# Routing in 18 slots, and a second expert product that holds W2 still

## The chip, the cores and the metric

One core of one Trainium2 chip runs the whole program. The metric is device time in microseconds (us), the time of one execution of the kernel; lower is better. Several executions are timed and the median is given.

## The reference, cut to what matters

Input `x` has 32 images of 16x16 pixels with 64 channels: 8192 tokens of 64 numbers. A layer of windowed attention with a 3x3 convolution beside it is followed by a mixture of eight experts, of which each token uses two.

```python
x = x + conv_ref(ln_c(x), ...)        # attention in 8x8 windows, 8 heads; local 3x3 conv; w_out
t = to_tokens(x)
t = t + ffn_ref(ln_t(t), Wg, bg, W1, b1, W2, b2)

def ffn_ref(x, Wg, bg, W1, b1, W2, b2):          # 8192 x 64
    top_w, top_i = top_k(xf @ Wg + bg, 2)
    w_dense = sum(one_hot(top_i, 8) * softmax(top_w)[..., None], axis=1)
    for e in range(8):
        h = gelu(xf @ W1[e] + b1[e], approximate=False)      # 256 hidden
        out = out + w_dense[:, e:e+1] * (h @ W2[e] + b2[e])
```

## The kernel before, in words

**Attention.** The 8192 tokens are 64 tiles of 128 (`NT`), four tiles to a group (`TG`), so 16 groups (`NG`). Every engine runs its own `body(g)` over groups; within a group, `u` counts the four tiles, and 4*g + u is called a slot. In each slot TensorE (PE) makes the scores (line 1335: eight products with outputs on two column halves), VectorE (DVE) takes maximum, difference and sum (lines 1016 to 1027), ScalarE (ACT) the exponential (744), GpSimd (POOL) normalises (`pn`, 604), PE transposes (1418) and multiplies by values (1429), ACT evicts. Once a group PE runs the convolution (1356) and the output product (1397), ACT evicts it with its bias (`ys`, 777), PE turns it back (1383), and DVE adds the residual and takes the statistics of the second layer norm (1046 to 1051). Every engine takes its instructions strictly in the order in which they are written; semaphores link the engines.

**Routing.** Tokens are routed in batches (`BATCH`, line 97): seven of two groups, then two of one group. A batch's steps are written into slots by hand: `stats_slot(b)` is the slot in which its statistics are ready, and `PLANS[b]` gives for each step the number of slots after it: `norm` (layer norm on POOL, `token_norm`, 541), `halves` and `low` (split to float16, ACT 651 and POOL 576, or DVE for late batches), `turned` (PE transpositions), `xs` (ACT eviction, 666), `gate` and `gate_out` (gate product and its eviction, 673), `logits`, `top`, `index`, `classes` (DVE), `tanh` (ACT), `ranks` and `ranks_out` (positions within a class by PE, 1302, evicted by ACT, 687), `weights`, `place` (DVE, 965), `send` (POOL, 582 to 590). A class is a pair of experts; there are 28 (`CLS`). `send` writes one tile's rows by an indirect DMA to the place of their class in DRAM (`rows_hbm`). In POOL's `body` (594) the order within a slot is: the slot's `pn`, part of the next first layer norm, then the due `norm`, `low` and `send`.

**After attention.** DVE computes from the counts which rows each block holds (1131 to 1149), PE turns that table (1450), DVE copies it (1151). SP waits until all sends have landed and loads rows (458 to 471).

**Blocks.** There are 91 (`BLOCKS`): 28 with a fixed pair of experts, 63 with a pair from the table, whose weights DVE copies to a ring of 21 records (`wcur`, 267; `take_weights`, 1158). A block is 128 rows and two experts. PE's loop (1487) does for each j: `ffn1(j)` (1458, eight float16 products, line 1467), `rows_t(j + 2)` (1452, a transposition), `ffn2(j - 1)` (1471): a bias product (1477), then four float32 products (1481), with the activations `hh` still (128 columns) and W2 moving (64 columns). The profile counts a float32 product as two instructions. ACT evicts the transposed rows (806) and makes four GELUs (817), each released by its own half of `ffn1`; each quarter of `ffn2` waits for its own GELU. DVE's `combine(j)` (1171) adds the two experts' outputs with their weights and the residual, POOL stores by an indirect DMA (620 to 626), in four lanes.

Of the kernel before, what the change touches and what calls it, by code (L numbers as in the profile page):

```python
# [61 lines left out]
def real(g):  # L62

    return 0 <= g < NG
# [32 lines left out]
BATCH = [(2 * b, 2) for b in range(NG // 2 - 1)] + [(NG - 2, 1), (NG - 1, 1)]  # L97
NB = len(BATCH)
LATE = NG // 2 - 3
WINDOWS = 3  # L100


def stats_slot(b):
# [8 lines left out]
PLANS = {b: STEADY for b in range(2)}  # L112
PLANS[2] = dict(STEADY, send=(29, 30, 30, 31, 31, 32, 32, 33))
PLANS[3] = dict(STEADY, classes=(22, 22), tanh=23, weights=24, ranks=23, ranks_out=23, place=24, send=(25, 25, 26, 26, 27, 27, 28, 28))
PLANS[4] = dict(norm=(1, 2, 3), halves=(5, 6, 7, 8), low=(6, 8), turned=13, xs=14, gate=15, gate_out=15, logits=16, top=(16, 16),
                index=(17, 17), classes=(18, 18), tanh=19, weights=19, ranks=19, ranks_out=19, place=20, send=(20, 20, 21, 21, 22, 22, 23, 23))
PLANS[5] = dict(norm=(1, 1, 1), halves=(2, 3, 4, 5), low=(4, 6), turned=8, xs=8, gate=9, gate_out=9, logits=10, top=(10, 11),
                index=(11, 11), classes=(12, 12), tanh=13, weights=13, ranks=13, ranks_out=14, place=14, send=(15, 15, 15, 16, 16, 16, 17, 17))
PLANS[6] = dict(norm=(1, 1, 1), halves=(2, 2, 3, 3), low=(3, 4), turned=5, xs=5, gate=6, gate_out=6, logits=6, top=(6, 6),
                index=(7, 7), classes=(7, 7), tanh=8, weights=8, ranks=8, ranks_out=9, place=9, send=(10, 10, 11, 11, 12, 12, 13, 13))  # L120
PLANS[7] = dict(norm=(1, 1, 1), halves=(2, 2), low=(3,), turned=4, xs=4, gate=5, gate_out=5, logits=5, top=(5,),
                index=(5,), classes=(6, 6), tanh=6, weights=6, ranks=7, ranks_out=7, place=7, send=(9, 9, 9, 9))
PLANS[8] = dict(norm=(1, 1, 1), halves=(2, 2), low=(2,), turned=3, xs=3, gate=3, gate_out=3, logits=3, top=(4,),
                index=(4,), classes=(4, 4), tanh=4, weights=4, ranks=5, ranks_out=5, place=5, send=(6, 6, 6, 6))
# [24 lines left out]
def program(nc, x, w_q, w_k, w_v, w_local, b_local, w_out, b_out, wg, bg, w1, b2, w2b1, cst, cst16, rows_hbm, out):  # L149
    ctx = ExitStack()  # L150
    with ctx:
# [104 lines left out]
        def records(flat, first, count):  # L256
# [10 lines left out]
        wcur = (records(x_sb[:].rearrange("p t c -> p (t c)"), 0, 4) + records(zf, xt0 + 3 * C, 2) + records(af, 2 * 4 * P, 3)  # L267
                + records(bd[:].rearrange("p b t k j -> p (b t k j)"), 0, 2) + records(rowb[:].rearrange("p t r -> p (t r)"), 0, 10))
# [104 lines left out]
        ffn2_done = sem("ffn2_done")  # L373
        comb_step = sem("comb_step")
# [21 lines left out]
        def rank_words(b):  # L396
            n = TG * BATCH[b][1] + 1
            return turn[XT][:, P:P + n * CLS] if b < WINDOWS else turn[X16][:, 0:n * CLS]

        hidb = [[banks[0], banks[1]], [banks[5], banks[6]]]  # L400
        xtb = [banks[2], banks[3]]
        outb = [banks[4], banks[7]]
# [71 lines left out]
        def _(pool):  # L474
# [119 lines left out]
            def body(g):  # L594
                nn = sh(g, 2)
                for u in range(TG):
                    t, v = tile(g, u)
# [13 lines left out]
                    for b, k in due("norm", g, u):  # L611
                        token_norm(b, k)
                    for b, k in due("low", g, u):
                        if b < LATE:
                            low_half(groups(b)[k])
                    for b, k in due("send", g, u):
                        send(b, k)
# [15 lines left out]
        def _(act):  # L633
# [82 lines left out]
            def body(g):  # L716
                nxt = sh(g, 1)
                for u in range(TG):
                    if real(nxt):
                        if u == 1:  # L720

                            wait(act, x16_done, at(nxt, 1, 1))
                            wait(act, conv_done, at(nxt, 1, -1))
                            if is_step(nxt, 0):
                                act.wait_ge(zeroed, 1)
                            b = nxt % 2
                            src = half(turn[X16])
                            nc.scalar.copy(xsp[:, b, :, 1:1 + HI, 2:2 + WI],
                                           src.rearrange("p (m y c) -> p m y c", m=IG, y=HI)).then_inc(xsp_ready, 1)
                        if u in (2, 3):  # L730
# [59 lines left out]
                    for b, k in due("xs", g, u):  # L790
                        second_xs(b)
                    for b, k in due("gate_out", g, u):
                        gate_out(b)
# [4 lines left out]
                    for b, k in due("ranks_out", g, u):  # L798
                        ranks_out(b)
            steps(body, -1, LAST)  # L800

            def rows_t(j):

                wait(act, xt3_done, j + 1)
                wait(act, hid_done, 2 * (j - 2))
# [725 lines left out]
```

## Time and profile before

| | |
|---|---|
| median of 3 runs | 582.71 us (574.51, 582.71, 585.08) |
| the profiled execution's own time | 574.51 us |
| its span, first to last instruction | 572.4 us |
| busy: PE, PEld, DVE, ACT, POOL | 469.4, 352.2, 376.9, 345.6, 313.6 us |
| granted PE clock, mean | 0.897 of 2.4 GHz |

PE is the matmul unit, PEld its weight loads, SP the engine that issues plain DMAs. Times in the profile are microseconds from the span's start unless marked ns. "<-PE bank L1467" behind a row says that the engine sat idle before this instruction and what ended that. Matmuls are pipelined: a duration runs from start to modelled end, so the distance of two starts is what an instruction costs PE. Some matmul records can be missing.

### The profile page before, as it was taken

What the parts mean: (1) busy time and instruction counts of PE and PEld (TensorE: products, weight loads), DVE (VectorE), ACT (ScalarE), POOL (GpSimd) and SP (SyncE); (2) the same over time, 40 slices, a digit from 0 to 9 for tenths busy, and PEclk for the clock granted to TensorE, in tenths of its full rate; (3) what the DMA queues carried; (4) which work ended last, traced back from release to release, by engine and by line L of the source; (5) the groups of instructions that cost most, each with busy time, mean ns of one, the idle gap of its engine ahead of it and who ended that gap; (6) DMA issues with size and microseconds to landing.
All of it is one profiled execution on the core that took longest, in us unless ns stands there. A gap on an engine that the chain in (4) does not pass through costs nothing.

```text
span 572.4 us, 12901 instructions
## 1 busy us (share of the span) xinstructions
PE 469.4 (82%) x4081; PEld 352.2 (62%) x4081; DVE 376.9 (66%) x1283; ACT 345.6 (60%) x940; POOL 313.6 (55%) x484
## 2 busy tenths in 40 slices
PE   5999898999999999989797621109998999998881
PEld 5466565666566665656464311009887888898881
DVE  5898988776778789797699546514555555345450
ACT  3566776886968769677465320207676676557660
POOL 4043346546474556877637777752555555445552
PEclk9999999999999999999798765556999989569897
DMA  8628000000000000000000011112222222212200
GB/s 245 139 64 178 2 1 0 3 1 2 1 2 2 2 2 15 12 21 15 11 15 30 30 38 43 46 56 58 56 51 53 54 56 54 56 34 62 57 13 0
DMA packets 36169, 22.58 MB, mean 39 GB/s; under 512 B 13536, under 2 KB 33755, under 8 KB 36104
## 3 DMA queue, kind: packets, MB, share of 16 engines
q1 hardware_dynamic: 30312, 14.77, 11.0%
q0 software_dynamic: 4960, 6.72, 3.6%
q8 instruction: 33, 0.54, 0.4%
q10 hardware_dynamic: 832, 0.28, 0.2%
q14 instruction: 32, 0.26, 0.2%
HBM read 12.94 MB, written 9.27 MB: 39 GB/s over the span
## 4 chain that ended last, share of the span: by engine, by line
PE 51%; issue 16%; DVE 13%; POOL 10%; ACT 6%; DMA 1%; SPq 0%; POOLq 0%; ACTq 0%; DVEq 0%
PE bank L1481 17%; PE bank L1467 8%; PE bank L1335 5%; POOL rows_hbm L590 5%; PE bank L1429 4%; PE bank L1397 3%; DVE mx L1016 3%; PE bank L1418 2%; PE bank L1262 2%; PE bank L1356 2%; POOL pn L604 2%; DVE sm L1024 2%; DVE sc L1019 1%; PE bank L1456 1%; DVE bd L1038 1%
## 5 line engine op out<-in xcount | busy, mean ns | idle before, releaser
L604 POOL TENSOR_TENSOR pn<-pe_,rs 128x256 f32<-128x256 f32 x128 | 77.7, 627 | 133.1 <-DVE rs L1027 124.6
L626 POOL DMA_INDIRECT out<-zs x91 | 91.2, 1002 | 90.4 <-DVE zs L1179 57.6
L1176 DVE SCALAR_TENSOR_TENSOR zs<-bank,zs 128x64 f32<-128x64 f32 x91 | 25.6, 281 | 79.5 <-PE bank L1481 57.9
L590 POOL DMA_INDIRECT rows_hbm<-rowb,posu x64 | 64.2, 1003 | 18.9 <-issue 17.7
L1335 PE MATMUL bank<-bd,aa 128*64 128x128 f32 x1024 | 70.9, 281 | 0.5 <-ACT aa L737 0.5
L1429 PE MATMUL bank<-pt,bt 128*128 128x256 f32 x256 | 67.8, 388 | 3.5 <-ACT zs L757 3.5
L744 ACT ACTIVATE pe_<-sc 128x512 f32<-128x512 f32 x64 | 40.5, 634 | 47.1 <-DVE sc L1019 46.9
L1335 PEld LDWEIGHTS bank<-bd,aa 128*64 128x64 f32 x1024 | 55.5, 138 | 19.1 <-issue 12.7
L1016 DVE TENSOR_REDUCE mx<-bank 128x8 f32<-128x512 f32 x64 | 43.7, 683 | 25.6 <-PE bank L1335 25.0
L1429 PEld LDWEIGHTS bank<-pt,bt 128*128 128x128 f32 x256 | 44.7, 195 | 7.2 <-ACT pt L752 3.7
L817 ACT ACTIVATE aa<-bank,rowb 128x128 f32<-128x128 f32 x120 | 37.1, 387 | 16.0 <-PE bank L1467 15.4
L1019 DVE TENSOR_TENSOR sc<-bank,mx 128x512 f32<-128x512 f32 x64 | 44.2, 691 | 2.2
L737 ACT ACTIVATE aa<-bank 128x512 f32<-128x512 f32 x64 | 35.1, 600 | 15.0 <-PE bank L1262 15.0
L1024 DVE TENSOR_REDUCE sm<-pe_ 128x8 f32<-128x512 f32 x64 | 43.2, 674 | 0.0
L1418 PE MATMUL bank<-ident,pn 128*128 128x128 f32 x256 | 40.1, 280 | 3.6 <-POOL pn L604 3.3
L806 ACT COPY zs<-bank 128x128 f16<-128x128 f16 x91 | 26.0, 286 | 27.8 <-PE bank L1456 27.6
L752 ACT COPY pt<-bank 128x512 f32<-128x512 f32 x64 | 36.9, 576 | 8.5 <-PE bank L1418 8.5
L817 ACT ACTIVATE aa<-bank,wrec 128x128 f32<-128x128 f32 x112 | 34.5, 397 | 12.1 <-PE bank L1467 11.5
L757 ACT COPY zs<-bank 128x512 f32<-128x512 f32 x64 | 37.9, 592 | 5.3 <-PE bank L1429 3.4
L1418 PEld LDWEIGHTS bank<-ident,pn 128*128 128x128 f32 x256 | 28.8, 142 | 17.3 <-issue 10.5
L659 ACT ACTIVATE rowb<-rowb,nm,rstd 128x64 f16<-128x64 f32 x64 | 27.0, 446 | 18.0 <-POOL nm L574 18.0
L1481 PE MATMUL bank<-rowb,aa 128*128 128x64 f32 x240 | 35.7, 292 | 2.0 <-ACT aa L817 1.4
(245 smaller groups left out, 1088.7 us busy)
## 6 DMA issues: line engine op xcount, KB each, us to landing
zs<-rows_hbm SPq DMA_DIRECT2D x91, 66.0 KB
wloc<-in_L_conv_w_local SPq DMA_DIRECT2D x2, 1152.0 KB, 9.1
rows_hbm<-zrow SPq DMA_DIRECT2D x1, 1914.0 KB, 14.5
x_sb<-in_x SPq DMA_DIRECT2D x3, 512.0 KB, 9.8
out<-zs POOLq DMA_INDIRECT x91
wloc<-in_L_ffn_W SPq DMA_DIRECT2D x2, 512.0 KB, 6.3
rows_hbm<-rowb,posu POOLq DMA_INDIRECT x64
wrec<-in_w2b SPq DMA_DIRECT2D x1, 520.0 KB, 5.1
```

What stands on the lines that cost most here:

```text
L590: nc.gpsimd.indirect_dma_start(out=rows_hbm, out_offset=bass.IndirectOffsetOnAxis(ap=posu[:, t:t + 1], axis=0), in_=rowb[:, t], in_offset= ...
L604: ins = nc.gpsimd.tensor_tensor(pn[:, v % 2, :].rearrange("p (a y k c) -> p a k y c", a=PAIRS, k=2, c=WSZ)[:, :, k], pe_[:, v % 2].rearran ...
L626: nc.gpsimd.indirect_dma_start(out=out, out_offset=bass.IndirectOffsetOnAxis(ap=idx_j, axis=0), in_=ob[:, j % LANES], in_offset=None, boun ...
L817: nc.scalar.activation(hh[:, j % 2, q], hidb[j % 2][x][:, k * P:(k + 1) * P], ACT.Gelu, scale=1.0 / (XS * WS), bias=weights_of(j)[:, x, R_ ...
L1016: nc.vector.tensor_reduce(mx[:, v % 2], src, axis=AX.X, op=ALU.max).then_inc(mx_ready, 1)
L1019: nc.vector.tensor_tensor(sc[:, v % 2], src, mx[:, v % 2].unsqueeze(2).broadcast_to([P, HEADS, WT]), ALU.subtract).then_inc(sub_ready, 1)
L1024: nc.vector.reduce_sum(sm[:, v % 2], pe_[:, v % 2], axis=AX.X).then_inc(sum_ready, 1)
L1335: last = nc.tensor.matmul(dots[v % 2][w * WT:(w + 1) * WT, pr * P:(pr + 1) * P], aa[:, b, pr, w * TG * WT + v * WT:w * TG * WT + (v + 1) * ...
L1418: last = nc.tensor.transpose(ptb[:, pr * P:(pr + 1) * P], pn[:, v % 2, pr * P:(pr + 1) * P], ident[:])
L1429: last = nc.tensor.matmul(zo[:, :, :, w, :], bt[:, t % 2, 2 * v + w], pt[:, v % 2, :, w * WT:(w + 1) * WT], start=True, stop=True)
L1467: last = nc.tensor.matmul(hidb[j % 2][x][:, k * P:(k + 1) * P], w1c, xtt[:, j % 3], start=(h == 0), stop=(h == 1))
L1481: last = nc.tensor.matmul(o[:, x * C:(x + 1) * C], hh[:, j % 2, q], weights_of(j)[:, x, R_W2 + k * C:R_W2 + (k + 1) * C], start=False, sto ...
```

## The change

Routing: batches are eight of two groups; the plan is denser (a steady batch sends in slots 18 to 25 after its statistics); on POOL `norm`, `low` and `send` stand ahead of the slot's `pn`; for the first five batches `xs` and `gate_out` stand at the start of ACT's slot; for the first four `ranks` and `ranks_out` stand with the transposition `X16`, in the same bank. Blocks: both experts' hidden values share a bank; the second product holds W2 still (64 columns each, expert x on column half x) and moves the activations; ACT (even blocks) or DVE (odd) evicts the result to `ysb`; a product with the identity turns it back and adds it to the bias product. A new step `back` follows one iteration later; `combine` waits for it. The table's transposition moves into the loop, to its third iteration. The ring has 25 records. Cut to its core:

```diff
-BATCH = [(2 * b, 2) for b in range(NG // 2 - 1)] + [(NG - 2, 1), (NG - 1, 1)]
+BATCH = [(2 * b, 2) for b in range(NG // 2)]
-STEADY = dict(norm=(1, 2, 3), halves=(5, 6, 7, 8), low=(6, 8), turned=13, xs=14, gate=17, gate_out=18, logits=20, top=(21, 21),
-              index=(21, 22), classes=(22, 23), tanh=24, weights=25, ranks=25, ranks_out=26, place=29,
-              send=(29, 30, 31, 32, 33, 34, 35, 36))
...
+STEADY = dict(norm=(1, 2, 3), halves=(4, 5, 6, 7), low=(6, 8), turned=9, xs=10, gate=10, gate_out=11, logits=11, top=(12, 12),
+              index=(13, 13), classes=(13, 14), tanh=15, ranks=15, ranks_out=15, weights=16, place=17,
+              send=(18, 19, 20, 21, 22, 23, 24, 25))
+PLANS = {b: STEADY for b in range(3)}
+PLANS[3] = dict(STEADY, send=(18, 19, 20, 20, 21, 21, 22, 22))
+PLANS[4] = dict(STEADY, top=(12, 12), index=(12, 12), classes=(13, 13), tanh=14, ranks=14, ranks_out=14, weights=15, place=15,
+                send=(16, 16, 17, 17, 18, 18, 18, 18))
+PLANS[5] = dict(norm=(2, 2, 3), halves=(4, 4, 5, 5), low=(5, 6), turned=7, xs=7, gate=8, gate_out=8, logits=9, top=(10, 10),
+                index=(10, 10), classes=(10, 10), tanh=12, ranks=12, ranks_out=12, weights=13, place=13, send=(18,) * 8)
+PLANS[6] = dict(norm=(2, 2, 2), halves=(6, 6, 7, 7), low=(7, 8), turned=9, xs=9, gate=10, gate_out=10, logits=10, top=(11, 11),
+                index=(11, 11), classes=(11, 11), tanh=12, ranks=12, ranks_out=12, weights=13, place=13, send=(14,) * 8)
+PLANS[7] = dict(norm=(1, 1, 1), halves=(2, 2, 3, 3), low=(3, 4), turned=4, xs=5, gate=5, gate_out=5, logits=5, top=(6, 6),
+                index=(6, 6), classes=(6, 6), tanh=7, ranks=7, ranks_out=7, weights=7, place=7, send=(8,) * 8)
 @block.scalar
-            for j in range(BLOCKS):
-                wait(act, ffn2_done, j - 1)
-                for q in range(4):
-                    if q == 2 and j + 2 < BLOCKS:
-                        rows_t(j + 2)
-                    x, k = q // 2, q % 2
-                    wait(act, hid_done, 2 * j + x + 1)
-                    nc.scalar.activation(hh[:, j % 2, q], hidb[j % 2][x][:, k * P:(k + 1) * P], ACT.Gelu, ...)
+            for j in range(BLOCKS + 1):
+                if j < BLOCKS:
+                    wait(act, ffn2_done, j - 1)
+                    wait(act, hid_done, j + 1)
+                    for q in range(4):
+                        if q == 2 and j + 2 < BLOCKS:
+                            rows_t(j + 2)
+                        x, k = q // 2, q % 2
+                        nc.scalar.activation(hh[:, j % 2, q], hidb[j % 2][:, q * P:(q + 1) * P], ACT.Gelu, ...)
+                if j % 2 == 1:
+                    wait(act, ffn2_done, j)
+                    wait(act, out_done, j - 2)
+                    nc.scalar.copy(ysb[:, 0], yb[0][:, 0:P]).then_inc(ysb_ready[0], 1)
 @block.vector
-            for j in range(BLOCKS):
-                combine(j)
-                while taken < 2 * DYN and taken * BLOCKS < (j + 3) * 2 * DYN:
+            for j in range(1, BLOCKS + 2):
+                if j % 2 == 0 and j <= BLOCKS:
+                    wait(dve, ffn2_done, j)
+                    wait(dve, out_done, j - 2)
+                    nc.vector.tensor_copy(ysb[:, 1], yb[1][:, 0:P]).then_inc(ysb_ready[1], 1)
+                if j > 1:
+                    combine(j - 2)
+                if j == 2:
+                    dve.wait_ge(tb_done, 1)
+                    nc.vector.tensor_copy(tbu[:], outb[1][0:3, 4 * P - DYN - 1:4 * P]).then_inc(table_ready, 1)
+                    dve.wait_ge(table_ready, 1)
+                while j > 1 and taken < 2 * DYN and taken * (BLOCKS - 5) < (j + 1) * 2 * DYN:
 @block.tensor
             def ffn2(j):
+                wait(pe, ysb_ready[j % 2], j // 2)
+                wait(pe, gelu_ready, 4 * j + 4)
+                for k in range(2):
+                    for x in range(2):
+                        last = nc.tensor.matmul(yb[j % 2][x * C:(x + 1) * C, 0:P], weights_of(j)[:, x, R_W2 + k * C:R_W2 + (k + 1) * C],
+                                                hh[:, j % 2, 2 * x + k], start=(k == 0), stop=(k == 1), skip_group_check=True)
+                last.then_inc(ffn2_done, 1)
+            def back(j):
                 wait(pe, comb_ready, j - 1)
                 if j == 1:
                     pe.wait_ge(table_ready, 1)
+                wait(pe, ysb_ready[j % 2], j // 2 + 1)
                 o = outb[j % 2][:, 0:2 * C]
                 nc.tensor.matmul(o, seq16[:, 1], weights_of(j)[:, :, R_B2:REC].bitcast(F16), start=True, stop=False, ...)
-                for q in range(4):
-                    x, k = q // 2, q % 2
-                    wait(pe, gelu_ready, 4 * j + q + 1)
-                    last = nc.tensor.matmul(o[:, x * C:(x + 1) * C], hh[:, j % 2, q], weights_of(j)[:, x, R_W2 + k * C:R_W2 + (k + 1) * C],
-                                            start=False, stop=(k == 1), skip_group_check=True)
-                last.then_inc(ffn2_done, 1)
+                nc.tensor.matmul(o, ysb[:, j % 2], ident[:], start=False, stop=True, skip_group_check=True).then_inc(out_done, 1)
-            for j in range(BLOCKS + 1):
+            for j in range(BLOCKS + 2):
                 if j < BLOCKS:
                     ffn1(j)
                 if j + 2 < BLOCKS:
                     rows_t(j + 2)
-                if j > 0:
+                if 0 < j <= BLOCKS:
                     ffn2(j - 1)
+                if j > 1:
+                    back(j - 2)
+                if j == 2:
+                    pe.wait_ge(tb_ready, 1)
+                    nc.tensor.transpose(outb[1][0:3, 4 * P - DYN - 1:4 * P], tb[0:DYN + 1, 0:3], ident[...]).then_inc(tb_done, 1)
```

## Rows read from the trace of the kernel before

**Rows 1.** Span and mean granted clock of the one core.

```profile
core 0: 572.4 us, clock 0.897
```

**Rows 2.** Windows: length, busy us (instructions) of PE, PEld, DVE, ACT, POOL; clock, DMA share, GB/s.

```profile
108.00:211.00 103.00, 102.50 (x837) 66.03 (x834) 79.13 (x202) 80.11 (x175) 57.48 (x116) 1.00 0.01 2
...
314.70:386.20 71.50, 17.29 (x107) 10.49 (x106) 32.94 (x213) 12.94 (x37) 51.47 (x81) 0.57 0.13 42
...
396.90:489.10 92.20, 82.97 (x931) 78.98 (x930) 49.54 (x171) 64.36 (x254) 50.81 (x51) 0.98 0.21 53
...
489.10:509.50 20.40, 20.40 (x137) 20.14 (x135) 8.25 (x29) 10.66 (x42) 8.08 (x8) 0.50 0.17 44
```

**Rows 3.** Timeline of ACT: the eviction that closes a group's attention (start, duration, instruction).

```profile
158.91 0.69 ACT L777 ACTIVATE ys<-bank,ybias 128x512 f32<-128x512 f32 x1
...
211.01 0.69 ACT L777 ACTIVATE ys<-bank,ybias 128x512 f32<-128x512 f32 x1
...
310.49 0.70 ACT L777 ACTIVATE ys<-bank,ybias 128x512 f32<-128x512 f32 x1
...
328.64 0.69 ACT L777 ACTIVATE ys<-bank,ybias 128x512 f32<-128x512 f32 x1 [3.78 <-issue]
```

**Rows 4.** Timeline: last normalised attention tile, then a layer norm that stands in front of ACT.

```profile
313.53 1.21 POOL L604 TENSOR_TENSOR pn<-pe_,rs 128x256 f32<-128x256 f32 x2
...
314.68 0.38 POOL L551 TENSOR_TENSOR vp<-st 128x8 f32<-128x8 f32 x1
...
319.66 1.43 ACT L659 ACTIVATE rowb<-rowb,nm,rstd 128x64 f16<-128x64 f32 x4 [5.44 <-POOL nm L574]
```

**Rows 5.** Line 590 after 314.7 us (ns min/median/max, first and last start); then the timeline.

```profile
L590 POOL DMA_INDIRECT rows_hbm<-rowb,posu x41: 967/972/1202, 320.2 to 380.6; - x41
...
380.63 0.97 POOL L590 DMA_INDIRECT rows_hbm<-rowb,posu  x1 [0.30 <-issue]
...
383.63 11.04 SPq L471 DMA_DIRECT2D zs<-rows_hbm  x13
```

**Rows 6.** Timeline: one batch's routing, from its layer norm to its positions.

```profile
357.99 0.20 POOL L574 TENSOR_TENSOR nm<-vp,rstd 128x4 f32<-128x4 f32 x1
...
370.32 0.17 DVE L977 CAST posu<-pos 128x4 uint32<-128x4 f32 x1
```

**Rows 7.** Timeline of PE in one block at the full clock.

```profile
399.73 0.22 PE L1477 MATMUL bank<-wrec,seq 128*128 128x128 f16 x1
...
400.68 0.61 PE L1467 MATMUL bank<-zs,wrec 128*128 128x128 f16 x8
...
401.18 0.22 PE L1477 MATMUL bank<-wrec,seq 128*128 128x128 f16 x1
```

**Rows 8.** Waits in the block stage: us in total, times, longest.

```profile
ACT aa L817 <- PE bank L1467: 43.8, 35, 2.3
```

**Rows 9.** Timeline of PE in attention, the third and fourth cut by short windows.

```profile
117.36 0.60 PE L1418 MATMUL bank<-ident,pn 128*128 128x128 f32 x4
...
117.80 1.03 PE L1429 MATMUL bank<-pt,bt 128*128 128x256 f32 x4
...
118.76 0.33 PE L1335 MATMUL bank<-bd,aa 128*64 128x128 f32 x2
...
118.76 0.66 PE L1335 MATMUL bank<-bd,aa 128*64 128x128 f32 x8
```

**Rows 10.** Timeline: a late GELU between two blocks.

```profile
413.63 0.61 PE L1467 MATMUL bank<-zs,wrec 128*128 128x128 f16 x8
...
414.69 0.62 ACT L817 ACTIVATE aa<-bank,wrec 128x128 f32<-128x128 f32 x2 [1.95 <-PE bank L1467]
...
415.11 1.37 PE L1481 MATMUL bank<-wrec,aa 128*128 128x64 f32 x8 [0.34 <-ACT aa L817]
...
416.32 0.61 PE L1467 MATMUL bank<-zs,wrec 128*128 128x128 f16 x8
```

**Rows 11.** Lines by form in the block stage: an eviction of 128x128 by ACT.

```profile
L806 ACT COPY zs<-bank 128x128 f16<-128x128 f16 x90 | 25.7, 286 | 11.3 <-PE bank L1456 11.2
```

More of the change, by code:

```diff
@@ L112 @@
[L112 to L124, printed above, removed]
+STEADY = dict(norm=(1, 2, 3), halves=(4, 5, 6, 7), low=(6, 8), turned=9, xs=10, gate=10, gate_out=11, logits=11, top=(12, 12),
+              index=(13, 13), classes=(13, 14), tanh=15, ranks=15, ranks_out=15, weights=16, place=17,
+              send=(18, 19, 20, 21, 22, 23, 24, 25))
@@ L373, in program @@
         ffn2_done = sem("ffn2_done")
+        ysb_ready = [sem(f"ysb_ready{i}") for i in range(2)]
+        out_done = sem("out_done")
         comb_step = sem("comb_step")
@@ L596, in body @@
                 for u in range(TG):
+                    for b, k in due("norm", g, u):
+                        token_norm(b, k)
+                    for b, k in due("low", g, u):
+                        if b < LATE:
+                            low_half(groups(b)[k])
+                    for b, k in due("send", g, u):
+                        send(b, k)
                     t, v = tile(g, u)
@@ L610, in body @@
                             normalise(nn, u)
[L611 to L617, printed above, removed]
             steps(body, 0, LAST)
@@ L718, in body @@
                 for u in range(TG):
+                    for b, k in due("xs", g, u):
+                        if b <= 4:
+                            second_xs(b)
+                    for b, k in due("gate_out", g, u):
+                        if b <= 4:
+                            gate_out(b)
                     if real(nxt):
@@ L729, in body @@
                                            src.rearrange("p (m y c) -> p m y c", m=IG, y=HI)).then_inc(xsp_ready, 1)
+                            for b_, k in due("ranks_out", g, u):
+                                ranks_out(b_)
                         if u in (2, 3):
@@ L790, in body @@
                     for b, k in due("xs", g, u):
-                        second_xs(b)
+                        if b > 4:
+                            second_xs(b)
                     for b, k in due("gate_out", g, u):
-                        gate_out(b)
+                        if b > 4:
+                            gate_out(b)
                     for b, k in due("halves", g, u):
@@ L804, in rows_t @@
                 wait(act, xt3_done, j + 1)
-                wait(act, hid_done, 2 * (j - 2))
+                wait(act, hid_done, j - 2)
                 nc.scalar.copy(xtt[:, j % 3], half(xtb[j % 2])[:, 0:P]).then_inc(xt3_ready, 1)
@@ L1173, in combine @@
                 row = xr[:, j % SLOTS]
-                wait(dve, ffn2_done, j + 1)
+                wait(dve, out_done, j + 1)
                 wait(dve, stored[j % LANES], 16 * (j // LANES))
@@ L1272, in window_read @@
                         wait(pe, gate_out_ready, b + 1)
-                    if b < WINDOWS and 4 * g - 1 <= stats_slot(b) + PLANS[b]["ranks"] <= 4 * g + 2:
-                        wait(pe, rank_ready, b + 1)
             def second_xt(b, g):
@@ L1306, in ranks @@
                 wait(pe, rank_ready, b)
-                if b < WINDOWS:
-                    wait(pe, x1_ready, at(sh(g, -2), 2, 2))
-                else:
-                    wait(pe, a_ready, PAIRS * NG)
+                wait(pe, a_ready, min(at(sh(g, 1), PAIRS, 0), PAIRS * NG))
                 if b == 0:
@@ L1358, in body @@
                             last.then_inc(conv_done, 1)
+                        for b, k in due("ranks", g, u):
+                            if b < 4:
+                                ranks(b, g)
                         if real(nxt):
@@ L1372, in body @@
                             do_a(nxt, 0)
+                            for b, k in due("ranks", g, 1):
+                                wait(pe, rank_ready, b + 1)
                             do_a(nxt, 1)
@@ L1466, in ffn1 @@
                         w1c = weights_of(j)[:, x, 0:R_W2].bitcast(F16)[:, h * HID + k * P:h * HID + (k + 1) * P]
-                        last = nc.tensor.matmul(hidb[j % 2][x][:, k * P:(k + 1) * P], w1c, xtt[:, j % 3], start=(h == 0), stop=(h == 1))
-                    if k == 1:
-                        last.then_inc(hid_done, 1)
+                        last = nc.tensor.matmul(hidb[j % 2][:, q * P:(q + 1) * P], w1c, xtt[:, j % 3], start=(h == 0), stop=(h == 1))
+                last.then_inc(hid_done, 1)
             def ffn2(j):
+                wait(pe, ysb_ready[j % 2], j // 2)
[6 more added lines that the diff above has]
+            def back(j):
                 wait(pe, comb_ready, j - 1)
```

34 lines of the change are left out of this document (17 added, 17 removed).

## The prediction

> **What bounds the kernel now.** I read the span first (572.4 us [rows 1]; the execution took 574.51, so 2.1 lie around it), then busy time by stage, then what ends the waits of each stage. Three stages have three different limits.
>
> Attention runs until 314.7 us. There TensorE (PE) is busy 102.50 of 103.00 us in the window that holds six groups [rows 2]: 17.1 us a group, and nothing off PE shortens it. One eviction closes each group; from the seventh to the tenth they stand (211.01 − 158.91) / 3 = 17.4 us apart, from the tenth to the fifteenth (310.49 − 211.01) / 5 = 19.9 [rows 3]. So the later groups lose 2.5 us each. In that stretch GpSimd (POOL) also sends routed rows, and a layer norm of the second half stands in one piece on POOL: its first instruction starts at 314.68, and ACT, whose next instruction in order needs the result, has idled 5.44 us when it goes on at 319.66 [rows 4].
>
> The tail, 314.7 to 386.2, is POOL's: it is busy 51.47 of 71.50 us, PE 17.29, and PE's clock is granted at 0.57 [rows 2]. After the last normalised attention tile (ends at 313.53 + 1.21 = 314.74 [rows 4]) there are still 41 of the 64 sends to come, from 320.2 to 380.6 [rows 5]. Without two layer norms of some 4.6 us that lie between them this is (60.4 − 9.2) / 40 = 1.28 us from send to send: 0.97 of the instruction and 0.30 idle [rows 5]. The last send ends at 381.60, and SP issues the first row load at 383.63 [rows 5]. Positions were there long before: the last batch has them at 370.49 [rows 6].
>
> The block stage starts at 386. A block undisturbed at the full clock takes PE 401.18 − 399.73 = 1.45 us: 0.95 for bias and second product, 0.50 for the first product and a transposition [rows 7]. But in the stretch 396.9 to 489.1, ACT's 254 instructions, five a block, make 51 blocks in 92.2 us: 1.81 each [rows 2]. So 0.36 of each is lost in waits, chiefly GELUs that come late (ACT waited 43.8 us for PE, 35 times [rows 8]). From 489.1 to 509.5 the clock was 0.50 (1.2 GHz) although PE was busy 20.40 of 20.40 us [rows 2]; with 18 products a block its 137 products are 7.6 blocks, 2.7 us each.
>
> **Sends and routing.** The plan puts a batch's sends 11 slots earlier (18 to 25 after its statistics, from 29 to 36). Counted by slots, batches 0 to 3 and four sends of batch 4 come before the last attention tile, so 28 sends stay behind it instead of 41. The price is paid in attention: eight groups with a send per slot instead of five. POOL has room (57.48 us busy in six groups [rows 2] is 9.6 a group; four sends add 5.1, together 14.7 of 17.4), and sends fill the gap ahead of a normalisation as before. I take 18.4 us for each of groups 8 to 15, between 17.4 and 19.9 [rows 3]. The layer norm of batch 5 is now spread over two slots, with its halves two slots behind it, so the lump in attention goes. Group 15 then closes at 158.9 + 8 × 18.4 = 306, 4 us earlier; the bounds are 12 earlier and 8 later.
>
> The tail from the last normalised tile on, in POOL's order: layer norm of batch 6, 4.7 (314.7 to 319.4 in rows 4, before ACT's wait ends), and four sends, 5.1; these lie beside the rest of attention, which now takes about 11.5 us: the eviction came 328.64 − 314.74 = 13.9 after the tile [rows 3, 4], less some 5 of the stall that goes, plus transposition and residual. Then the layer norm of batch 7, 4.7 (now at 16.2), the sends of batch 5, 8 × 1.28 = 10.2 (26.4). Note what is queued here: batch 5's positions are ready early, but its sends stand behind batch 7's norm, as POOL goes in order. Batch 6's positions now wait in DVE's order behind batch 7's halves: about 29, so POOL waits 2.5 us; 10.2 more (39). Batch 7 has eight tiles where the last had four. Four take 370.49 − 357.99 = 12.5 us from norm to positions [rows 6]; eight take at most twice that with some DVE work for batch 6 between, 22 by my estimate: 38, hidden. The last eight sends end at 49.3, against 381.60 − 314.74 = 66.9 before. That is 17.6 less; with the 4 of attention **−22 us**. Bounds: no waits for positions, 47 and attention 12 earlier, −32; both batches in series (16 + 22 + 22 + 10 = 70) and attention no faster, +3. The table's transposition, moved behind the first blocks, costs nothing: it ended before the sends did.
>
> **The second product.** Each block drops four float32 products with 64 moving columns (0.95 with the bias [rows 7], so 0.89) and gets four with W2 held still, 128 moving columns and outputs on two column halves, then one identity product of 128x128. The form with two halves runs in attention: two instructions start together, and short windows show 0.33 us for one pair and 0.66 for four pairs from start to last end [rows 9], so a pair costs 0.11. Four products are eight instructions, four pairs: 0.44 if everything around them overlaps, 0.66 if the start and end of the mode do not. I take 0.66, since the row has other work before and after it as the block has. If the halves did not overlap, 0.88 + 0.22. The identity product is two instructions; single ones of this shape stand (117.80 − 117.36) / 4 = 0.11 apart [rows 9]: 0.22. With the bias, 0.06: 0.66 + 0.22 + 0.06 = 0.94 against 0.95. **0 us** of 91 blocks; bounds (0.72 − 0.95) × 91 = −21 and (1.16 − 0.95) × 91 = +19.
>
> The Trainium skill ("TensorEngine Tiling (Array Packing)", Performance Considerations) recommends this swap of still and moving side with column tiling for 64 columns and promises two-fold; by that the product would cost 0.45. The same page (Key Properties) says that a change of tiling mode drains the engine, and by that the pairs' 0.22 above 0.44 stays in each block. The row of the pairs shows more of the second than of the first.
>
> **New waits.** The product now waits for all four GELUs of its block at once, and the GELUs for all of the first product; before, each quarter waited for its own. First product starts at 0, ends at 0.61 [rows 7]; ACT's busy time is 64.36 / 51 = 1.26 a block [rows 2]; with 0.1 for the signals the product may start at 1.97. PE's order reaches it at 1.45 + 0.50 = 1.95. So the slack is nil; before, the first quarter's GELU took 0.42 to release it (414.69 to 415.11 [rows 10]) and had about 1 us of slack. Where a GELU is late, this slack hid part of it: ACT idled 1.95, and the two first products stand 2.69 apart instead of 1.45, 1.24 lost [rows 10]. All of it shows now: 0.7 more, for some 25 of the 35 waits [rows 8] at the full clock, is at most 17; if the lateness begins on PE itself, it is 0. I take **+6**. Each block also gets an eviction of about 0.29 [rows 11] to SBUF, alternately on ACT and DVE: 0.14 more a block, ACT 1.26 to 1.40, DVE 49.54 / 51 = 0.97 to 1.1, both under 1.45. The identity product comes an iteration later, so the eviction has about half a microsecond to spare on ACT, and one more stage drains at the end: **+1.5**.
>
> **Sum.** 574.5 − 22 + 0 + 6 + 1.5 = 560 on the profiled execution's time. That execution is the fastest of three; the median is 8 higher, and the trace shows the kind of thing that can differ: a stretch at half clock like that of 489 us costs 20.4 × (1 − 1.45 / 2.7) = 9.4. I add half of the 8: **564 us**. Its own range is 549 to 574.
>
> **Rivals.** (a) The column halves come at half the price, without the 0.22: −20 us, 544. For it: the pairs start together. Against it: the 0.66 for four pairs. The skill's two-fold rule, named above, is this case. 0.12. (b) The tail does not get shorter, because batch 7's eight tiles and batch 6 go through DVE in series behind the norm: 70 instead of 49, 564 + 18 = 582, no change. For it: every batch's chain crosses four engines in order. Against it: POOL has 16 sends to do meanwhile. 0.20. (c) Slower: the evictions and GELUs become the limit of the block loop. At the full clock a block then waits for ACT, 1.40 plus the signals both ways, about 0.4 us, at each block that ACT evicts and the next one. From +0.25 a block it eats the tail's gain; at +0.4, 36 us, and with (b)'s half, it ends at 564 + 36 = 600. For it: no slack by the sum above, ACT's order holds the eviction between two blocks' GELUs. Against it: ACT at 1.40 of 1.45. 0.12. A sentence from the skill that speaks against the change is this one, same page (PSUM Bottleneck): tiling speeds up the products, not the eviction, which may become the limit; here it would mean (c). The forecast holds 0.56.
>
> **Chances.** A measurement of this kernel tells about 2% from no change: 571 and 594. Faster: the forecast but for its edge, and (a): 0.66. Within 2%: (b) and that edge, 0.22. Slower: (c), 0.12. Range 543 to 584: it leaves out most of (c) and the half of (a) below.
>
> **What would show it.** Right: 28 sends after the last normalised tile; last send about 20 us earlier after it; the clock low at the first blocks as before; undisturbed blocks at 1.45 us, eight instructions of the second product in about 0.66; ACT and DVE busier by 0.14 a block. Wrong: undisturbed blocks near 1.25 (a) or above 1.7 (c); POOL idle in the tail for more than 5 us between sends (b); groups 8 to 15 over 19.9 us apart.

## The result and the profile after

The kernel after takes 560.66 us (median of 12 runs, 556.95 to 565.55); the kernel before, run beside it, 581.26. The ratio is 0.973 with a 95% interval of 0.967 to 0.979: faster. Ratios, here and below, compare only the fast executions of the two kernels, so this one is not the quotient of the medians (0.965). The forecast was 564 us, 543 to 584. The profiled execution took 559.30 us; before, it was 574.51. All lines in this section are of the kernel after.

Span and granted clock (before: 0.897 [rows 1]), then windows: length, busy us (instructions) of PE, PEld, DVE, ACT, POOL; clock, DMA share, GB/s.

```profile
core 0: 556.8 us, clock 0.936
```

```profile
312.80:360.50 47.70, 11.32 (x88) 8.05 (x87) 25.70 (x157) 11.82 (x30) 35.86 (x55) 0.59 0.12 39
360.50:372.90 12.40, 7.11 (x55) 5.47 (x56) 0.84 (x4) 5.89 (x19) 0.00 (x0) 0.50 0.30 71
...
441.10:546.90 105.80, 86.98 (x1103) 69.48 (x1099) 62.88 (x215) 74.11 (x300) 56.56 (x58) 1.00 0.18 47
...
371.50:544.00 172.50, 144.69 (x1776) 115.74 (x1775) 101.78 (x351) 120.31 (x485) 87.08 (x88) 0.97 0.19 47
```

The first line is the tail from the last normalised tile to the last send: 47.7 us, 66.9 before. The last line is the block stage between the bias products of the first and the last block: 172.5 us, clock 0.97. The same stretch before, 388.2 to 559.4, took 171.2 us at 0.89. So the whole gain lies ahead of the blocks, and yet TensorE's clock in the blocks is higher than before. From 441.1 to 546.9 it did not fall once; before, it fell for 20.4 us at 489.1 [rows 2].

Timelines of ACT and POOL: the evictions that close groups 7, 15 and 16 (as rows 3); the last normalised tile and the last send, with the summary line of the sends behind that tile (as rows 4 and 5).

```profile
160.64 0.69 ACT L786 ACTIVATE ys<-bank,ybias 128x512 f32<-128x512 f32 x1
...
309.00 0.69 ACT L786 ACTIVATE ys<-bank,ybias 128x512 f32<-128x512 f32 x1
...
318.92 0.69 ACT L786 ACTIVATE ys<-bank,ybias 128x512 f32<-128x512 f32 x1 [1.67 <-PE bank L1420]
```

```profile
311.60 1.21 POOL L612 TENSOR_TENSOR pn<-pe_,rs 128x256 f32<-128x256 f32 x2
...
359.49 0.97 POOL L591 DMA_INDIRECT rows_hbm<-rowb,posu  x1 [0.31 <-issue]
362.53 6.70 SPq L472 DMA_DIRECT2D zs<-rows_hbm  x12
```

```profile
L591 POOL DMA_INDIRECT rows_hbm<-rowb,posu x28: 966/972/1141, 318.1 to 359.5; - x28
```

Groups 8 to 15 stand (309.00 − 160.64) / 8 = 18.55 us apart, against 17.4 and then 19.9 before [rows 3]. The sixteenth follows 9.9 us after the fifteenth, where it took 18.2 before: ACT's wait of 5.44 us for a layer norm [rows 4] no longer stands between the two; its longest there is 2.21 us. Behind the last tile there are 28 sends instead of 41; the last ends at 360.5 instead of 381.6 [rows 5].

Timeline of PE: one undisturbed block (as rows 7).

```profile
455.47 0.23 PE L1509 MATMUL bank<-pn,seq 128*128 128x128 f16 x1
455.54 0.44 PE L1510 MATMUL bank<-ident,aa 128*128 128x128 f32 x2
455.82 0.61 PE L1489 MATMUL bank<-zs,rowb 128*128 128x128 f16 x8
456.26 0.22 PE L1478 MATMUL bank<-ident,zs 128*128 128x128 f16 x1
456.41 0.66 PE L1498 MATMUL bank<-aa,rowb 128*64 128x128 f32 x8
457.00 0.23 PE L1509 MATMUL bank<-rowb,seq 128*128 128x128 f16 x1
```

From bias to bias 1.53 us; before, 1.45. Bias 0.07, turning back 0.28, first product 0.44, transposition 0.15, the eight instructions of the second product 0.59. Before, first product and transposition took 0.50 [rows 7].

Timeline: a late GELU (as rows 10); then the waits of the block stage (as rows 8): us in total, times, longest.

```profile
479.45 0.61 PE L1489 MATMUL bank<-zs 128*128 128x128 f16 x8
...
481.31 0.61 PE L1489 MATMUL bank<-zs,aa 128*128 128x128 f16 x8
481.46 0.62 ACT L830 ACTIVATE aa<-bank,zs 128x128 f32<-128x128 f32 x2 [0.63 <-PE bank L1489]
```

```profile
ACT aa L830 <- PE bank L1489: 46.2, 50, 2.9
...
PE bank L1498 <- ACT aa L830: 23.8, 27, 2.7
```

The GELU at 481.46 cannot belong to the product that starts at 481.31, since that one runs until 481.92. It belongs to the one recorded from 479.45 to 480.06. The trace's own time for that product's signal is 481.37, 1.3 us after the recorded end; for the product before it, recorded until 478.53, it is 478.54. This row is the key to what follows.

### The profile page after: what moved, and what is told of

Read it like the earlier page. It is cut to its first block, busy times and chain, and to the rows that moved or that the text cites. A ratio compares the mean times of both kernels' runs of the same rounds, so it can differ in the third digit from the quotient of the medians.

```text
span 556.8 us, 13576 instructions
## 1 busy us (share of the span) xinstructions
PE 453.1 (81%) x4262; PEld 315.4 (57%) x4262; DVE 396.1 (71%) x1307; ACT 354.1 (64%) x982; POOL 311.2 (56%) x471
## 3 DMA queue, kind: packets, MB, share of 16 engines
q1 hardware_dynamic: 30312, 14.77, 11.7%
## 4 chain that ended last, share of the span: by engine, by line
PE 47%; DVE 17%; issue 14%; POOL 11%; ACT 6%; DMA 1%; SPq 0%; POOLq 0%; another core or an unknown queue 0%; ACTq 0%; DVEq 0%
PE bank L1498 9%; PE bank L1489 8%; POOL rows_hbm L591 5%; PE bank L1353 5%; PE bank L1452 5%; PE bank L1510 4%; ACT aa L830 4%; DVE mx L1033 3%; PE bank L1441 3%; DVE sm L1041 2%; PE bank L1374 2%; PE bank L1420 2%; PE bank L1285 2%; PE bank L1509 2%; POOL pn L612 2%
## 5 line engine op out<-in xcount | busy, mean ns | idle before, releaser
L627 POOL DMA_INDIRECT out<-zs x91 | 90.0, 989 | 97.1 <-DVE zs L1193 61.5
L591 POOL DMA_INDIRECT rows_hbm<-rowb,posu x64 | 64.9, 1013 | 21.1 <-issue 20.1
L1452 PE MATMUL bank<-pt,bt 128*128 128x256 f32 x256 | 65.9, 380 | 0.3 <-ACT zs L766 0.3
L746 ACT ACTIVATE aa<-bank 128x512 f32<-128x512 f32 x64 | 34.8, 595 | 13.5 <-PE bank L1285 13.4
L1510 PE MATMUL bank<-ident,aa 128*128 128x128 f32 x182 | 41.3, 309 | 0.0
L1201 DVE COPY aa<-bank 128x128 f32<-128x128 f32 x45 | 13.0, 289 | 39.0 <-PE bank L1498 24.6
L1374 PE MATMUL bank<-xsp,cv 128*128 128x512 f16 x144 | 36.5, 398 | 0.0
```

The source lines that it names most:

```text
L591: nc.gpsimd.indirect_dma_start(out=rows_hbm, out_offset=bass.IndirectOffsetOnAxis(ap=posu[:, t:t + 1], axis=0), in_=rowb[:, t], in_offset= ...
L627: nc.gpsimd.indirect_dma_start(out=out, out_offset=bass.IndirectOffsetOnAxis(ap=idx_j, axis=0), in_=ob[:, j % LANES], in_offset=None, boun ...
L1374: last = nc.tensor.matmul(attb[:], cv[:, k].rearrange("p a c -> p (a c)"), rhs, start=(k == 0), stop=False, skip_group_check=True)
L1452: last = nc.tensor.matmul(zo[:, :, :, w, :], bt[:, t % 2, 2 * v + w], pt[:, v % 2, :, w * WT:(w + 1) * WT], start=True, stop=True)
L1510: nc.tensor.matmul(o, ysb[:, j % 2], ident[:], start=False, stop=True, skip_group_check=True).then_inc(out_done, 1)
```

## The experiments

For each kernel I took the start of the bias product, one for each of 91 blocks, out of its one profiled execution. "Undisturbed" is the commonest of the short spacings, "average" the block stage over 90. What is lost above the undisturbed block is split into blocks that a half-clock stretch touches (by over 0.3 us) and the others. Ratios are against the kernel before, timed beside each run, with 95% intervals. The split of the loss is book-keeping on one execution of each kernel.

| kernel | ratio | undisturbed, us | average, us | half clock, us | lost at half clock, us | lost at full clock, us |
|---|---|---|---|---|---|---|
| before | 1 | 1.45 | 1.90 | 36.0 | 19.1 | 21.5 |
| after | 0.973 [0.967, 0.979] | 1.53 | 1.92 | 11.6 | 5.7 | 29.3 |
| e1 routing only | 0.975 [0.968, 0.983] | 1.45 | 1.94 | 32.4 | 19.6 | 24.4 |
| e2 blocks only | 1.013 [1.008, 1.019] | 1.53 | 1.99 | 20.5 | 15.8 | 25.5 |
| e3 same half twice | 0.984 [0.975, 0.994] | 1.54 | 1.96 | 14.8 | 6.7 | 31.4 |
| e4 finer GELU wait | 0.978 [0.972, 0.985] | 1.53 | 1.99 | 10.2 | 4.6 | 37.3 |
| e5 y in half width | 0.984 [0.975, 0.993] | 1.31 | 2.02 | 31.2 | 22.0 | 41.7 |
| e6 evict on DVE | 0.981 [0.972, 0.990] | 1.53 | 1.98 | 15.1 | 11.7 | 29.3 |
| e7 one column half | 1.031 [1.022, 1.041] | 2.37 | 2.35 | 0 | 0 | −2.2 |
| e8 = e5 and e6 | 0.983 [0.974, 0.991] | 1.31 | 2.03 | 29.2 | 22.5 | 42.7 |
| e9 three waits less | 0.971 [0.965, 0.976] | 1.53 | 1.98 | 18.2 | 12.5 | 27.8 |
| e10 six waits more | 0.981 [0.974, 0.987] | 1.53 | 2.01 | 18.2 | 13.0 | 30.5 |
| e11 six products more | 0.971 [0.959, 0.983] | 1.86 | 2.00 | 6.8 | 3.0 | 9.1 |
| e12 ten products more | 1.000 [0.996, 1.004] | 2.09 | 2.12 | 0 | 0 | 3.4 |

### The change in two halves: e1 and e2

e1 is the kernel after with the blocks of before, e2 the kernel before with the blocks of after.

```
e1:  BATCH, PLANS, rank_words, order of POOL, ACT and PE in attention   as after
     hidb, outb, weight ring, GELUs, combine, ffn1, ffn2, table         as before
e2:  the other way round
```

> Routing of after (18 slots, eight batches, new order of the queues) with the blocks of before (activations held still, no turning back, the table turned ahead of the first block). Both theories: the last send ends near 360.5 us instead of 380.6, and 28 sends lie behind the last normalised tile: 21 us off the blocks' start. Theory 1, the shorter half-clock stretches of after (11.6 us in the blocks against 36) belong to the new form of the second product: they stay at about 36 us here, the 91 blocks take 171 us as before, the time is 581 - 21 = 560 us, ratio 0.963 to 0.966, no slower than after. Theory 2, they come from the other routing and start: about 12 us of half clock only, blocks 159 us, time about 548 us, ratio 0.943.

> Routing of before with the blocks of after. Both theories: last send near 381 us as before, undisturbed block 1.53 us against 1.45, extra waits of about 6 us. Theory 1 (half-clock stretches follow the form of the second product): half clock in the blocks near 12 us, +7 +6 -12, block stage 172 us, time about 582 us, ratio 0.995 to 1.01. Theory 2 (they follow routing and start): half clock near 36 us, block stage 184 us, time about 594 us, ratio 1.02. Rival, the two halves' gain is only bought where the routing leaves it room: ratio under 0.99.

The last send of e1, then the block stages, first of e1, then of e2 (columns as in the windows above).

```profile
361.39 0.97 POOL L585 DMA_INDIRECT rows_hbm<-rowb,posu  x1 [0.30 <-issue]
```

```profile
368.90:543.60 174.70, 154.78 (x1612) 148.74 (x1611) 88.66 (x304) 114.51 (x453) 88.56 (x89) 0.91 0.19 48
```

```profile
395.10:573.90 178.80, 147.74 (x1775) 118.26 (x1774) 100.90 (x351) 121.38 (x486) 87.02 (x88) 0.94 0.18 45
```

In e1 the last send ends at 362.4, the block stage has 32 us of half clock, near the 36 of before, and the ratio is 0.975: theory 1's picture, with 0.01 less gain than it said; theory 2's 0.943 is out. So the routing alone brings what the whole change brings, within the intervals. e2 fell between the theories: 20.5 us of half clock, 1.013. The new blocks alone cost about 1%. 0.975 × 1.013 = 0.988 is more than the 0.973 of both together; why the new blocks cost less behind the new routing is not settled.

### Do the column halves work: e3 and e7

```
e3:  -for k in range(2): for x in range(2): matmul(yb[x * C:(x + 1) * C, 0:P], ...)
     +for x in range(2): for k in range(2): matmul(yb[x * C:(x + 1) * C, 0:P], ...)
e7:  +for x in range(2): for k in range(2): matmul(yb[0:C, x * P:(x + 1) * P], ...)
     -matmul(o, ysb[:, j % 2], ident[:], ...)
     +for x in range(2): matmul(o[:, x * C:(x + 1) * C], ysb[:, j % 2, x * P:(x + 1) * P], ident[0:C, 0:C], ...)
```

> After, with the four second products in the order expert by expert (the same column half twice in a row) instead of alternating. Theory 1, two products run beside each other only where neighbours lie on different halves: of three changes of half two are lost, the eight instructions take about 0.85 us instead of 0.59, +0.26 us in each of 91 blocks, +20 to +26 us less what GELU hides: time 575 to 587 us, ratio 1.00 to 1.01. Rival, the order within a group does not matter, as each half has its own queue, or as there is no overlap at all and the 0.59 us is eight times a pitch: eight instructions at 0.59 us, time as after, ratio 0.973.

> After, without column halves: all four second products write partitions 0 to 63, the two experts in different columns of the bank; the eviction takes 256 columns of 64 partitions, and two float32 identity products of 64 rows turn it back. Theory 1, the prediction's reason (two products run side by side on the two column halves): without the halves eight instructions take 0.11 us each as in before, 0.89 instead of 0.59, the block 1.83 us or more, time at least 585 us, ratio 1.00 to 1.05. Theory 2, the halves themselves buy nothing, and an instruction costs the longer of its weight load and its moving columns (64 weight columns instead of 128): the eight instructions stay at 0.55 to 0.62 us, the block at 1.50 to 1.60, with the longer evictions a time of 560 to 572 us, ratio 0.973 to 0.990.

One block of PE in e3, then one in e7, then e7's block stage.

```profile
447.23 0.66 PE L1498 MATMUL bank<-aa,bd 128*64 128x128 f32 x8
447.82 0.23 PE L1509 MATMUL bank<-bd,seq 128*128 128x128 f16 x1
```

```profile
450.42 1.09 PE L1498 MATMUL bank<-aa,zs 128*64 128x128 f32 x8
451.44 0.23 PE L1509 MATMUL bank<-zs,seq 128*128 128x128 f16 x1
451.60 0.66 PE L1511 MATMUL bank<-ident,aa 64*128 64x64 f32 x4
452.19 0.62 PE L1489 MATMUL bank<-zs,aa 128*128 128x128 f16 x8
452.65 0.22 PE L1478 MATMUL bank<-ident,zs 128*128 128x128 f16 x1
452.80 1.09 PE L1498 MATMUL bank<-aa 128*64 128x128 f32 x8
```

```profile
375.40:586.80 211.40, 211.40 (x1955) 174.86 (x1954) 106.44 (x350) 125.96 (x484) 87.58 (x89) 1.00 0.15 38
```

Without halves (e7) the eight instructions stand 0.109 us apart and take 1.02 from start to bias; with halves, 0.59, the middle pairs 0.109 apart. The first instruction and the end of the product take together 0.15 more than that in both kernels, so this extra is not the price of running side by side. So the halves do run side by side: e7's theory 1. They do so in e3 too, where neighbours lie on the same half: 0.59 again, and my theory on the order falls. e3's 1% above after cannot come from the product, and the two intervals overlap. e7's time is not the halves' price alone: of the 0.84 us by which its block is longer, 0.43 are the product; turning back in four instructions takes 0.59 instead of 0.28, and the bias 0.16 instead of 0.07. The Trainium skill ("TensorEngine Tiling (Array Packing)") says that tiles work independently of each other (Key Properties); the traces of e3 and e7 agree. The same page of the Trainium skill (Performance Considerations) names 2x column tiling for 64 columns; the traces show this two-fold in the distance of the middle pairs, and 1.02 / 0.59 = 1.7-fold for the whole product.

e7 held a surprise: not one signal more than 0.7 us late, TensorE busy for all of 211.40 us, clock 1.00. No other kernel had shown that.

### Is it the GELU wait, or ScalarE: e4, e5, e6, e8

```
e4:  GELU order 0, 2, 1, 3;  in ffn2, inside "for k":  wait(pe, gelu_ready, 4 * j + 2 + 2 * k)
e5:  ysb as float16;  matmul(o, ysb[:, j % 2], ident16[:], ...)
e6:  -ScalarE: copy(ysb[:, 0], yb[0])     VectorE copies both, one each loop
e8:  e5 and e6 together
```

> After, with the GELUs in the order 0, 2, 1, 3 and TensorE's second product waiting for two of them ahead of its first pair and for all four ahead of its second. Theory 1, the 6 us of new waits come from the one wait for all four GELUs: half of it or more goes, 3 to 6 us, time 555 to 557 us, ratio 0.963 to 0.968. Rival, the stalls come from TensorE's signals that reach ScalarE and VectorE 1 to 1.5 us late in a few blocks, or ScalarE is itself full: time as after within 2 us, ratio 0.970 to 0.976, with stalls of over 0.8 us in five or six blocks as in after.

> After, with the second product evicted to SBUF as float16 and turned back by one float16 identity product instead of the two instructions of a float32 one (the result carries float16's rounding). Theory 1, TensorE's own instructions set the undisturbed block: the turning back falls from 0.277 us to about 0.12, the block from 1.53 to about 1.38, 90 blocks 13 us shorter, time 547 us, ratio 0.950. Rival, ScalarE is the limit right behind it (four GELUs and a rows copy at 0.265 us and half an eviction of 0.30: 1.47 us a block): the block stays at 1.47 or above, at most 5 us gained, 555 to 561 us, ratio 0.964 to 0.973.

> After, with all evictions of the second product on VectorE, none on ScalarE. ScalarE falls from 1.47 to 1.33 us a block, VectorE rises from about 1.25 to 1.40. Theory 1, the new waits come from ScalarE at 1.47 of 1.53 us, which catches nothing up after a late signal: the excess over the undisturbed block at the full clock (29 us in after) falls by 5 to 12 us, time 549 to 556 us, ratio 0.955 to 0.966. Rival, the wait only changes its engine (VectorE's evictions stand behind its combines and weight copies): excess 27 to 35 us, time as after or some us more, ratio 0.970 to 0.985.

> Both edits together: y in float16 with one identity instruction, and all its evictions on VectorE. Theory, ScalarE is the limit right behind TensorE: only with both does the undisturbed block fall to about 1.40 us (VectorE's 1.40, ScalarE's 1.33, TensorE's 1.38), 11 us off 90 blocks and some of the excess, time 540 to 550 us, ratio 0.94 to 0.955. Rival, signals and late wakes set the pace, not busy time: undisturbed 1.40 but the excess grows by what the block loses, time 556 to 562 us, ratio 0.966 to 0.975.

One undisturbed block of e5, cut to its first and last instruction, and e5's block stage.

```profile
445.34 0.61 PE L1489 MATMUL bank<-zs,sc 128*128 128x128 f16 x8
...
446.71 0.61 PE L1489 MATMUL bank<-zs,pe_ 128*128 128x128 f16 x8
```

```profile
372.50:554.00 181.50, 134.17 (x1686) 103.07 (x1685) 98.68 (x351) 120.75 (x485) 87.22 (x88) 0.91 0.18 45
```

e4 gained nothing: theory 1, the one wait for all four GELUs, falls. e6 gained nothing: the excess at the full clock stayed at 29.3 us, its rival. e5 is the telling one. TensorE's block became 0.22 us shorter (best blocks 1.31; 1.37 in the rows above), 20 us over 90 blocks, and none of it arrived: the average rose to 2.02, half clock to 31.2 us, and the ratio is 0.984. Both theories fall, for the loss is not that ScalarE holds the block at 1.47; single blocks reach 1.31. e8, with ScalarE relieved, is no better, so its theory falls, and its rival's 0.966 to 0.975 is too low as well (the interval's lower end, 0.974, just touches it).

### What is the pace: e9 to e12

By now nine kernels with undisturbed blocks of 1.31 to 1.54 us had averages of 1.90 to 2.03. Either TensorE's instructions cannot come faster (e9, e10), or something else sets a pace near 1.9 us (e11, e12).

```
e9:  -wait(pe, gelu_ready, 4 * (j - 1)) in ffn1   -wait(pe, ysb_ready[j % 2], j // 2) in ffn2
     -wait(pe, xt3_ready, j - 1) in rows_t, for j > 1
e10: +four fulfilled waits in ffn1, +two in back
e11: -for q in range(4):   +for q in (0, 1, 2, 0, 1, 2, 3):        in ffn1
e12: -for q in range(4):   +for q in (0, 1, 2, 3, 0, 0, 1, 2, 3):
```

> After, without the three waits a block on TensorE that its own order already holds (the GELUs of block j-2 ahead of the first product of j, the rows copy of j-2 ahead of a transposition, the eviction of j-2 ahead of the second product): 44 instead of 47 TensorE instructions a block, counting weight loads and waits. In all kernels so far a block at the full clock takes 1.75 us (old form, 41 instructions) to 1.9 us (new form, 45 to 47) on average, whatever its undisturbed time of 1.31 to 1.53. Theory 1, the rate at which TensorE's instructions come is what sets this average: 6 per cent fewer, about 0.11 us off 90 blocks, 5 to 10 us, time 550 to 556 us, ratio 0.956 to 0.966. Rival, waits that are already fulfilled cost nothing and the late signals have another cause: ratio 0.970 to 0.982, excess over the undisturbed block 26 to 38 us.

> After, with six more waits a block on TensorE that are fulfilled already: 53 instructions instead of 47. Theory 1 (rate of TensorE's instructions): the average block at the full clock goes from 1.88 to about 2.1 us, +15 to +22 us, time 575 to 583 us, ratio 1.00 to 1.01, the undisturbed block still near 1.53. Rival, fulfilled waits cost nothing: time and average as after, ratio 0.970 to 0.982. Third, each wait takes its time in TensorE's order: the undisturbed block itself rises by 0.1 to 0.2 us and the excess stays or falls.

> After, with three quarters of the first product done twice (six of its eight instructions again to the same place, the result unchanged): 6 x 0.056 = 0.34 us more for TensorE in each block, undisturbed 1.86 us. Theory 1, the average block of 1.88 us at the full clock is a pace that something other than TensorE's own instructions sets, and the late signals are only TensorE running ahead of it: the added work fills the waits, average 1.9 to 1.95 us, excess over the undisturbed block under 10 us instead of 29, time 560 to 572 us, ratio 0.965 to 0.985. Rival, each late signal is an event with a time of its own: the 0.34 us come on top in each block, 30 us, time 585 to 597 us, ratio 1.01 to 1.03, excess 25 us or more.

> After, with five quarters of the first product added (ten instructions to places that are written again): 0.56 us more, undisturbed 2.09 us. Theory 1 (a pace near 1.9 us a block that is not TensorE's): the block is TensorE's alone, 2.09 to 2.15 us, excess under 5 us, no half-clock stretches, block stage 188 to 192 us, time 575 to 583 us, ratio 0.99 to 1.00. Rival (events with a time of their own): 2.09 + 0.35, 50 us more, time 605 to 615 us, ratio 1.04 to 1.06.

Block stages of e11 and e12.

```profile
371.10:550.90 179.80, 170.14 (x2303) 142.81 (x2302) 99.74 (x350) 122.68 (x487) 86.92 (x89) 0.98 0.17 45
```

```profile
371.60:562.70 191.10, 186.14 (x2656) 159.68 (x2655) 100.77 (x350) 122.72 (x487) 87.74 (x89) 1.00 0.16 43
```

e9's 0.971 is its rival's, though the interval's lower end touches theory 1's 0.966; e10's 0.981 lies in the rival's range too, 0.8% above after where theory 1 wanted 3 to 4%, and the undisturbed block stayed. The rate of instructions is not what sets the pace. e12 came out as theory 1 said in every number, e11 in all but its average block (2.00 us for 1.9 to 1.95) and with its excess at the full clock under 10 us: 0.34 us more of TensorE work in each block, 30 us in all, do not show in the ratio (0.971 against 0.973), and in the profiled executions the block stage grew by 7.3 us (172.5 to 179.8), so at most a quarter arrived. 0.56 us made TensorE the limit, 191.1 us at clock 1.00, ratio 1.000. The added work went into the waits for the most part.

So while the undisturbed block lies between 1.31 and 1.86 us, TensorE's own time hardly shows in the stage: 20 us less (e5) and 30 us more (e11) both left the average near 2.0. What sets that average is still open. Not the GELU wait (e4), not ScalarE's evictions (e6), not the count of TensorE's instructions (e9, e10). A pace near 1.9 us that something else keeps is one reading and is not shown. Another is that signals come late the more rarely the longer TensorE's block is: in e11 72 of the 90 spacings are its own 1.86 or 1.87 us, and the loss stands in a few late places. No run tells the two apart. The row loads, the stores and VectorE's weight copies were not varied.

## Why the prediction came out as it did

The sum can be closed on the profiled executions, span 572.4 to 556.8:

| step | forecast, us | measured, us |
|---|---|---|
| routing: last send ends earlier | −22 | −21.1 |
| extra pipeline stage, last send to first bias (6.6 to 11.0) | +1.5 | +4.4 |
| undisturbed block, 90 times | 0 | +6.9 |
| new waits: lost at full clock (21.5 to 29.3) | +6 | +7.8 |
| half clock in the blocks (19.1 to 5.7 lost) | none | −13.4 |
| behind the last bias (13.1 to 12.8) | none | −0.3 |
| sum | −14.5 | −15.7 |

**Sends and routing** was right in place and size: 18.55 us a group for 18.4, 28 sends, 47.7 us of tail for 49.3. The tail gave 19.2 us for 17.6, attention 1.9 for 4 (the last normalised tile ends at 312.81 instead of 314.74). Rival (b), a tail that does not get shorter, falls: POOL never stood idle for more than 1.04 us ahead of a send. e1 shows that this part alone brings the gain.

**The second product** was mis-sized and, more to the point, mis-placed. The column halves work at half the price: four pairs would be 0.44. They take 0.59, and the step from first product and transposition to them grew by 0.09 (0.59 for 0.50), 0.68 together where I took 0.66; turning back costs 0.28, not 0.22. That made +6.9 us of undisturbed time. But e5 and e11 show that most of such a difference does not reach the total: it comes back, with the other sign, in the rows of lost time. That the stage hardly changed (171.2 to 172.5 us) is not because 0.94 equals 0.95, and to that extent the zero was luck. Rival (a) had a price of 20 us for such a gain; e5 made one of this size, and the time did not fall.

**New waits** had the right size and the wrong cause. I took the late GELUs for lateness that lost its slack behind one common wait. e4 took that wait apart and lost 8 us more, not 6 less, so the size was luck. Signals of TensorE come late before and after the change alike; with TensorE slowed they are fewer (e12) or gone (e7). ACT became busy for 1.36 us a block (74.11 us, 300 instructions at 5.5 a block) and VectorE for 1.15, 0.10 and 0.18 more, where 0.14 each was forecast.

**The clock** was the step that failed: "the clock low at the first blocks as before". It rose 12.4 us after the last send against 15.3 before, which left 1.4 us of half clock at the first blocks instead of 8.7; the 20.4 us at 489.1 [rows 2] did not come again. In all, half clock in the stage shrank from 36.0 us to 11.6, worth 13.4 us that had no term. The higher clock is not one execution's: the mean clock was 0.928 to 0.939 in all twelve of after, 0.852 to 0.915 in those of before that were timed beside e1. It offset the new blocks' 6.9 + 7.8 + 4.4 − 1.5 − 6 beyond forecast, 11.6 us. The total is close because these cancel, which was luck. e1 and e2 show that it goes with the blocks' form in part only: 32 us with the old form, 20.5 with the new one behind the old routing. Why the clock fell less often is open.

**The last term**, +4 from the profiled execution to the median, was +1.4 (559.30 to 560.66).

**Rival (c)** fell too: VectorE and ScalarE have the evictions, and the average block went from 1.90 to 1.92 us, not up by 0.4.

## What to carry to other kernels

Before pricing an edit in a stage by an engine's undisturbed time, divide the stage by its count: where the average lies well above the undisturbed unit (here 1.90 against 1.45), the engine's own instructions may not be on the path, and cheaper ones may bring nothing. The cheapest test is to add work that leaves the result as it is (e11): if 30 us of it hardly show, do not optimise there. And give the clock a term of its own when a change moves an engine's waits.

## What the hardware showed that I had not expected

- A product's signal can come well after its recorded end: 1.3 us for the GELU at 481.46 above. The Trainium skill ("Perfetto Trace Analysis", Per-instruction lifecycle) says that TensorE's recorded end is computed, and that the signal goes out once PSUM has acknowledged the bytes; by that, the trace agrees that busy time of PE need not end where the row ends. What held the signal up was not found.
- Among the signals that the traces hold, those over 0.7 us later than the median of their product came in some 18 clusters in the block stages of before and after, 24 in e5, 9 in e11, 8 in e12 and none in e7.
- TensorE's clock fell in the block stage only in kernels with such waits: each of the 21 falls in before, after and e1 to e4 came during or not long after a wait of TensorE, of 1.0 to 2.5 us, though not each wait was followed by a fall (2.71 us at 511.65 in after was not). In e12 and e7, with few waits or none, the clock stayed at its upper level (2.4 GHz) through the whole stage: more work, faster clock.
- Two column halves overlap even if the program changes from one to the other only once in the product (e3, 0.59 us).
